# Attention with routed experts on one core: q/k rows loaded over all positions at once, outputs of two head groups packed into 128 rows

## What was changed

Loads of q and k cover all 1024 positions instead of two halves, and one semaphore per group replaces two. After a group is evacuated, the sync engine moves its sums and its four heads' 16 output rows out of ot (now a ring of three) into oc, where two groups fill 128 partitions. Division and projection run on oc: 8 pairs of half sequences instead of 16, two matmuls per output tile instead of four. The output weight is loaded as it lies, and the output bias, which was a row of that weight, is now broadcast and added to x_sb by GpSimd ahead of the combine loop.

```diff
-FINAL = ([("divide", n) for n in range(2 * NG - 2)] + [("project", t) for t in range(QT)]
-         + [("divide", n) for n in range(2 * NG - 2, 2 * NG)] + [("project", t) for t in range(QT, B * QT)])
-BESIDE = 2 * NG - 2 + 3
+FINAL = ([("divide", n) for n in range(NG - 2)] + [("project", t) for t in range(QT)]
+         + [("divide", n) for n in range(NG - 2, NG)] + [("project", t) for t in range(QT, B * QT)])
+BESIDE = NG - 2 + 3
...
-        ot = sb("ot", [P, NG, S])
+        ot = sb("ot", [P, NOT, S])
+        oc = sb("oc", [P, NG // 2, S])
...
-        def load(queue, side, g, half):
+        def load(queue, side, g):
...
-                    src = qkd[0, p0:p0 + 1, g:g + 1, :, :, cols].rearrange("n g d j s -> (g n) d j s")
-                    src = src.broadcast_to([n, HD, HG, CH])
+                    src = qkd[0, p0:p0 + 1, g:g + 1].rearrange("n g d j s -> (g n) d j s")
+                    src = src.broadcast_to([n, HD, HG, S])
...
-                queue.dma_start(dst[HD * t0:HD * (t0 + n), :, cols], src).then_inc(done, DMA)
+                queue.dma_start(dst[HD * t0:HD * (t0 + n), :, :], src).then_inc(done, DMA)
...
+            sp.dma_start(wo_nat[:, :, :], out_w.rearrange("(c p) k -> p c k", p=P)).then_inc(s_wo, DMA)
+            sp.dma_start(ob[:, :], out_b.partition_broadcast(P)).then_inc(s_wo, DMA)
...
-            for oc in range(KC):
-                sp.dma_start(wo_nat[:, oc, :, :, 0:HD].rearrange("p g j d -> p (g j) d"),
-                              out_w[oc * P:(oc + 1) * P, :].rearrange("p (h d) -> p h d", d=HD)).then_inc(s_wo, DMA)
...
+            def move_out(g):
+
+                sp.wait_ge(s_ev, g * 2 + 3)
+                done = s_oc[g % NOT]
+                sp.dma_start(sums[:, 0, g, :], ot[HD::32, g % NOT, :].rearrange("j (c s) -> j c s", s=HG * S // P)
+                             ).then_inc(done, DMA)
+                for j in range(HG):
+                    first = (g % 2 * HG + j) * HD
+                    sp.dma_start(oc[first:first + HD, g // 2, :], ot[32 * j:32 * j + HD, g % NOT, :]).then_inc(done, DMA)
+
             for g in range(NG):
+                if g:
+                    move_out(g - 1)
                 if g + 1 < NG:
                     store_neg(g + 1, (g + 1) % 2)
                 if g + NBUF < NG:
                     sp.wait_ge(s_st, (g + 1) * (HG * NS))
-                    for half in range(2):
-                        for side in range(2):
-                            load(sp, side, g + NBUF, half)
+                    for side in range(2):
+                        load(sp, side, g + NBUF)
 
             for g in range(NG):
+                if g == NG - 1:
+                    move_out(g)
                 sp.wait_ge(s_rec, max(0, g - (NG - 3)) + 1)
...
             for g in range(NBUF):
-                for half in range(2):
-                    for side in range(2):
-                        load(pool, side, g, half)
+                for side in range(2):
+                    load(pool, side, g)
...
+            for q in range(4):
+                rows = x_sb[:, 4 * q:4 * q + 4, :]
+                g_.tensor_tensor(rows, rows, ob[:, :].unsqueeze(1).broadcast_to([P, 4, D]), ALU.add).then_inc(s_ob, 1)
+            pool.wait_ge(s_ob, 4)
             for n in range(3):
                 gather(n)
...
-            def spread_sums(g, spread):
...
-                    o = ot[:, n // 2, n % 2 * CH:(n % 2 + 1) * CH]
+                    o = oc[:, n // 2, n % 2 * CH:(n % 2 + 1) * CH]
                     v.tensor_tensor(o, o, bank(4 + m % 4), ALU.mult).then_inc(s_inv, 1)
...
-                if first and n in (0, QT // 2):
-                    pe.wait_ge(s_first[n // (QT // 2)][0], LOADS * DMA)
+                if first and n == 0:
+                    pe.wait_ge(s_first[0], LOADS * DMA)
...
-                    pe.wait_ge(s_invd[n // 2], 3 * DMA)
+                    for g in (n // 2 * 2, n // 2 * 2 + 1):
+                        pe.wait_ge(s_invd[g], 3 * DMA)
...
-                    for hg in range(H // HG):
-                        ins = te.matmul(bank(4 + m % 4, D), ot[:, n // QT * 4 + hg, n % QT * P:(n % QT + 1) * P],
-                                        wo_t[:, hg, :], start=hg == 0, stop=hg == 3)
+                    for c in range(KC):
+                        ins = te.matmul(bank(4 + m % 4, D), oc[:, n // QT * KC + c, n % QT * P:(n % QT + 1) * P],
+                                        wo_t[:, c, :], start=c == 0, stop=c == KC - 1)
```

More of the change, by code:

```diff
@@ L61 @@
 EARLY = 3
+NOT = 3
 def schedule():
@@ L124, in constants @@
     row = np.concatenate([E - e, (e[None, :] < e[:, None]).ravel(), np.tile(P * e, E), np.repeat(np.arange(NT), E)])
-    sel = (np.arange(P)[None, :] // 32 == np.arange(3 * HG)[:, None] % HG).astype(bf)
+    term = np.arange(6 * HG)
+    sel = (np.arange(P)[None, :] // HD == (term // (3 * HG) * HG + term % HG)[:, None]).astype(bf)
     perm = np.zeros((P, P), np.float32)
@@ L151, in build @@
         x_sb = sb("x_sb", [P, TT, D])
-        wo_t = sb("wo_t", [P, H // HG, D])
+        wo_t = sb("wo_t", [P, KC, D])
+        ob = sb("ob", [P, D])
         ident = sb("ident", [P, P])
         cbf = sb("cbf", [P, 5 * P], BF16)
-        sel = sb("sel", [3 * HG, P], BF16)
+        sel = sb("sel", [6 * HG, P], BF16)
         v_sb = sb("v_sb", [P, NG, QT, HG * HD])
@@ L231, in build @@
                 w_nat = now("w_nat", [P, 6, D])
-                wo_nat = now("wo_nat", [P, KC, H // HG, HG, 32])
+                wo_nat = now("wo_nat", [P, KC, D])
                 pos_t = now("pos_t", [AUXP, 2 * S], BF16)
@@ L241, in build @@
         sums_p = sb("sums_p", [P, 3, NG, HG * S // P], BF16)
-        inv = sb("inv", [3 * HG, NG, S], BF16)
+        inv = sb("inv", [6 * HG, NG // 2, S], BF16)
         qk2 = sb("qk2", [P, 2, HG, S], BF16)
-        ot = sb("ot", [P, NG, S])
+        ot = sb("ot", [P, NOT, S])
+        oc = sb("oc", [P, NG // 2, S])
         q_buf = [qs[:, 0], qs[:, 1], qk2[:, 0], qk3[:, 0]]
@@ L316, in build @@
         s_gad = sem("rows_added")
-        s_first = [[sem(f"first_half{half}_loaded{n}") for n in range(NBUF)] for half in range(2)]
-        s_ld = [[sem(f"half{half}_loaded{n}") for n in range(NBUF)] for half in range(2)]
+        s_first = [sem(f"first_rows_loaded{n}") for n in range(NBUF)]
+        s_ld = [sem(f"rows_loaded{n}") for n in range(NBUF)]
         s_vg = sem("vg_ready")
@@ L330, in build @@
         s_ev = sem("out_evacuated")
-        s_sums = [sem(f"sums_spread{i}") for i in range(3)]
+        s_oc = [sem(f"out_rows_moved{n}") for n in range(NOT)]
+        s_ob = sem("out_bias_added")
         s_invs = sem("inversion_step")
@@ L360, in build @@
         LOADS = 8
+        MOVES = 1 + HG
         SC = HD ** -0.5
-        def load(queue, side, g, half):
+        def load(queue, side, g):
             dst, order = (q_buf, k_buf)[side][g % NBUF], (Q_PARTS, K_PARTS)[side]
-            done = (s_first, s_ld)[g // NBUF][half][g % NBUF]
-            cols = slice(half * CH, (half + 1) * CH)
+            done = (s_first, s_ld)[g // NBUF][g % NBUF]
             for t0, n in ((0, 3), (3, 2), (5, 1)):
@@ L370, in load @@
                 if side == 0:
-                    src = qkd[0, p0:p0 + 1, g:g + 1, :, :, cols].rearrange("n g d j s -> (g n) d j s")
-                    src = src.broadcast_to([n, HD, HG, CH])
-                else:
-                    src = qkd[1, 0:n, g:g + 1, :, :, cols].rearrange("n g d j s -> (g n) d j s")
-                queue.dma_start(dst[HD * t0:HD * (t0 + n), :, cols], src).then_inc(done, DMA)
+                    src = qkd[0, p0:p0 + 1, g:g + 1].rearrange("n g d j s -> (g n) d j s")
+                    src = src.broadcast_to([n, HD, HG, S])
+                else:
+                    src = qkd[1, 0:n, g:g + 1].rearrange("n g d j s -> (g n) d j s")
+                queue.dma_start(dst[HD * t0:HD * (t0 + n), :, :], src).then_inc(done, DMA)
             rows = (N_ALIBI, N_AUX)[side]
-            queue.dma_start(dst[AUX0:AUX0 + rows, :, cols],
-                         auxd[side, g:g + 1, :, 0:rows, cols].rearrange("g j r s -> r (g j) s")
+            queue.dma_start(dst[AUX0:AUX0 + rows, :, :],
+                         auxd[side, g:g + 1, :, 0:rows, :].rearrange("g j r s -> r (g j) s")
                          ).then_inc(done, DMA)
@@ L396, in _ @@
             sp.dma_start(eb[:, :], ebias.partition_broadcast(P)).then_inc(s_c, DMA)
+            sp.dma_start(wo_nat[:, :, :], out_w.rearrange("(c p) k -> p c k", p=P)).then_inc(s_wo, DMA)
+            sp.dma_start(ob[:, :], out_b.partition_broadcast(P)).then_inc(s_wo, DMA)
+            sp.dma_start(wsd[:, :], sd_w).then_inc(s_wo, DMA)
             sp.wait_ge(s_zero, 2)
-            for oc in range(KC):
-                sp.dma_start(wo_nat[:, oc, :, :, 0:HD].rearrange("p g j d -> p (g j) d"),
-                              out_w[oc * P:(oc + 1) * P, :].rearrange("p (h d) -> p h d", d=HD)).then_inc(s_wo, DMA)
[L402 to L406, removed]
```

(52 more changed lines are left out.)

## What the kernel has to compute

```python
xn = layernorm(x)
# attention: b=2, s=1024, H=16, HD=16
q, k, v = split(xn @ qkv_w.T + qkv_b)
scores = einsum('bqhd,bkhd->bhqk', q, k) / sqrt(HD) + slopes * (k_pos - q_pos)
attn = softmax(where(causal, scores, -1e9))
a = einsum('bhqk,bkhd->bqhd', attn, v).reshape(b, s, d) @ out_w.T + out_b
# experts: E=16, top 2 by sigmoid(xn @ gate_w) + expert_bias, weights normalised
f = shared(xn) + sum_e comb[:, e] * (silu(g_e) * u_e @ experts_down[e])
return x + a + f
```

## Where the time went without the edit

| | before |
|---|---|
| median of 3 runs | 525.68 us (520.28 to 526.88) |
| profiled execution, own time | 524.39 us |
| profiled span | 522.6 us |
| mean granted TensorE clock | 0.961 |
| PE busy | 461.2 us (88%) |
| VectorE (DVE) busy | 323.1 us (62%) |
| ScalarE (ACT) busy | 249.6 us (48%) |
| GpSimd (POOL) busy | 198.8 us (38%) |
| moved by DMA | 64.60 MB, mean 124 GB/s |

### One profiled run, no edit

How to read it: one execution, slowest core, us unless ns; L and a number is a source line. 1 busy time by engine, 2 the same in 40 slices (tenths; PEclk the granted TensorE clock), 3 DMA queues, 4 the chain that set the end, 5 groups by cost and what they waited for, 6 DMA issues and landing times.

```text
span 522.6 us, 9031 instructions
## 1 busy us (share of the span) xinstructions
PE 461.2 (88%) x3049; PEld 271.4 (52%) x3050; DVE 323.1 (62%) x610; ACT 249.6 (48%) x567; POOL 198.8 (38%) x239
## 2 busy tenths in 40 slices
PE   4595999646966999996999999999999999999997
PEld 4454788525544666763444344444444444332676
DVE  3869985413433656676767867678586867844232
ACT  2620652112212333332767677676676767678300
POOL 3470777699940000006888888800000000000000
PEclk9799799978889999997999999999999999999999
DMA  8898998799999333424113323221120000010022
GB/s 284 188 403 257 316 324 286 245 164 161 200 190 182 110 118 120 128 80 143 42 45 111 106 87 109 71 75 59 52 79 16 3 3 3 1 13 6 3 90 73
DMA packets 65704, 64.60 MB, mean 124 GB/s; under 512 B 21934, under 2 KB 59538, under 8 KB 65634
## 3 DMA queue, kind: packets, MB, share of 16 engines
q1 hardware_dynamic: 51506, 47.85, 31.0%
q0 software_dynamic: 13056, 15.83, 14.2%
q10 hardware_dynamic: 1104, 0.41, 0.3%
HBM read 37.27 MB, written 27.13 MB: 123 GB/s over the span
## 4 chain that ended last, share of the span: by engine, by line
PE 45%; POOL 24%; DMA 13%; DVE 9%; issue 6%; ACT 2%; SPq 1%; POOLq 0%; DVEq 0%
PE ps L1248 8%; PE ps L1147 7%; PE ps L1234 6%; POOL yg L575 6%; POOL sorted_tokens L542 6%; PE ps L1222 6%; POOL yg L590 6%; PE ps L1268 5%; DMA x_in<-sorted_tokens 5%; POOL x_sb L595 5%; PE ps L1163 4%; DVE mx L970 3%; DMA sorted_outputs<-y_out 3%; DMA ks<-aux_rows 2%; PE ps L1137 2%
## 5 line engine op out<-in xcount | busy, mean ns | idle before, releaser
L718 ACT ACTIVATE pt<-ps 128x512 f32<-128x512 f32 (+3 forms) x384 | 167.3, 493 | 79.0 <-PE ps L1237 54.3
L970 DVE TENSOR_REDUCE mx<-ps 128x1 f32<-128x384 f32 (+6 forms) x189 | 153.5, 862 | 52.9 <-PE ps L1223 51.5
L1248 PE MATMUL ps<-pt,vg 128*32 128x512 f32 (+3 forms) x768 | 71.9, 492 | 0.0
L575 POOL DMA_INDIRECT yg<-sorted_outputs,slot_i x32 | 32.1, 1002 | 94.5 <-DMA sorted_outputs<-y_out 85.7
L1147 PE MATMUL ps<-w_gu,hx 128*128 x192 | 57.8, 428 | 4.3 <-issue 3.0
L1234 PE MATMUL ps<-qs,ks 111*128 111x512 bf16 (+3 forms) x192 | 56.0, 333 | 2.5 <-DMA qs<-nr 1.8
L1234 PE MATMUL ps<-qk 111*128 111x512 bf16 (+3 forms) x192 | 54.9, 329 | 2.2 <-POOL vg L547 0.6
L935 DVE COPY y_out<-ps 128x256 f32<-128x256 f32 x48 | 20.4, 424 | 57.0 <-PE ps L1163 52.2
L1237 PE MATMUL ps<-cbf 128*128 128x128 bf16 x256 | 52.5, 221 | 0.0
L691 ACT ACTIVATE hx<-ps 128x384 f32<-128x384 f32 (+1 forms) x48 | 22.9, 478 | 60.4 <-PE ps L1137 57.7
L1222 PE MATMUL ps<-qk 108*128 108x512 bf16 (+3 forms) x192 | 50.2, 328 | 1.8 <-DVE mx L970 1.3
(11 more groups left out here) (175 smaller groups left out, 736.4 us busy)
## 6 DMA issues: line engine op xcount, KB each, us to landing
sorted_tokens<-y_out SPq DMA_DIRECT2D x12, 512.0 KB, 5.0
qk_parts<-parts SPq DMA_DIRECT2D x16, 384.0 KB, 3.6
x_in<-sorted_tokens SPq DMA_DIRECT2D x48, 128.0 KB, 2.2
sorted_outputs<-y_out SPq DMA_DIRECT2D x48, 128.0 KB, 1.7
w_gu<-e_gu SPq DMA_DIRECT2D x1, 2816.0 KB, 13.3
x_sb<-x SPq DMA_DIRECT2D x4, 512.0 KB, 8.3
w_dn<-e_dn SPq DMA_DIRECT2D x1, 2048.0 KB, 8.6
y<-x_sb SPq DMA_DIRECT2D x16, 128.0 KB, 1.7
```

What stands on the lines that cost most here:

```text
L575: g_.indirect_dma_start(out=yg[:, n % 4, :], out_offset=None, in_=ysd, in_offset=bass.IndirectOffsetOnAxis(ap=slot_i[:, k, t:t + 1], axis= ...
L718: sc.activation(pt[:, s % 4, j, lo:CH], bank(n % 3)[:, lo:CH], ACT.Exp).then_inc(s_exp, 1)
L970: last = v.reduce_max(dst, src, axis=AX.X)
L1248: ins = te.matmul(ps[32 * j:32 * j + 32, OUT_BANK * CH + lo:(OUT_BANK + 1) * CH], vg[:, par, kb, j, :], pt[:, s % 4, j, lo:CH], start=kb = ...
```

## Expected

Transfers were taken to bound the expert tile loop, GpSimd's combine loop to sit on attention's path, and projection to matter at the end. 525.7 - 13 + 11 - 9 - 1 = 513.7 us, likeliest 512, range 499 to 524.

## Timing with the edit

New time over old: 1.0437, so slower.

| | before | after |
|---|---|---|
| median | 524.45 us (520.28 to 528.03, 10 runs) | 546.7 us (544.85 to 550.66, 10 runs) |
| ratio | | 1.0437 (95% interval 1.0397 to 1.0478) |
| profiled span | 522.6 us | 547.8 us |
| mean granted TensorE clock | 0.961 | 0.916 |
| PE busy | 461.2 us | 450.2 us |

The kernel became 22 us slower. Both TensorE and GpSimd were busy for a shorter time, so the loss is waiting. The page's chain of the kernel after (shares of the span) has two things further in front than the chain of before: a landing of k's position rows (5% of the span, 2% before), and the bias adds (L593), which are new.

What follows compares the result with a forecast made beforehand.

Steps and rivals of the forecast that it cites:

- The loads, -13 us forecast: Expert stage: whole-row q/k loads with half as many issues save 16 us, less a little for later first scores: -13 us.
- whole rows free a third of the load queue's time: Expert stage, queue 0 (58.9% of transfer time): a third of its time goes, 0.2 x 80 = 16 us.
- the half sentence: Expert stage: first scores now wait for the whole of group 0, a little off the 16 us, leaving -13 us.
- The bias adds, +11 us forecast: Attention, GpSimd: four 128x1024 adds ahead of the combine loop take 11.5 us at most, all on the path: +11 us.
- The last group and the end, -9 us forecast: Kernel's end: shorter projection -7, rest -2 more; -9 in all because output moves ahead of inverted sums may stall the last group.
- 7 us from the last 32 matmuls that fall away: Final projection: 64 matmuls per sequence become 32; the 64 last ones take 14.1 us, so 7 go.
- 2 from the rest of the end: Last group: way of last sums uncovered by shorter first projection, but eight divisions and some projection less: -2 us.
- the stall of the inverted sums: Last group: moving outputs on the sync queue ahead of the inverted sums may stall it; given as reason for -9 in all.
- The beginning, -1 us forecast: Kernel's beginning: the lighter load of the output weight gives -1 us.
- The strongest way to the other side: Whole kernel: loads bound by bytes, bias adds hold group 3 for 12 us, last group waits for inverted sums: 529 us.

## Afterwards

### Why the prediction was wrong

The prediction was 512 us, in a range of 499 to 524; the kernel took 546.7. The main cause of the slowdown is three new waits around the packing, not the packing. Whole-row loads of q and k held up the expert tiles: with the halves put back alone 10.3 us came back by the medians, 13.5 by the ratios to the kernel before. The issue order on the sync queue held back the inverted softmax sums, which the last division needs: with the order changed alone 9.5 us came back, 12.0 by the ratios. The bias adds stand on GpSimd in front of a loop without slack, in which it adds up the expert outputs (the combine loop): moved into idle time they gave back 5.4 us, 8.1 by the ratios. The intervals leave 4 to 5 us either way on each. With all three undone or moved the kernel took 519.2 us, 0.9853 of before (0.979 to 0.9915). Below, "in the trace" compares stretches of the two profiled runs, whose spans differ by 25.2 us.

**The loads, -13 us forecast, +8.6 us in the trace.** This is the largest failure, and two steps of it failed. The first was the estimate that whole rows free a third of the load queue's time. Its packets fell from 9860 to 5137 between 95 and 175 us, its share of transfer time only from 58.9% to 56.1%; in a stretch filled by loads 260 packets moved 151 GB/s and 836 packets 154 GB/s. The rate did not depend on packet size here, so fewer and longer rows bought nothing. The loads go to 16 to 48 partitions at a time. The Trainium skill's "SBUF — State Buffer", section "Door 1: The DMA port swizzle", says that the rate depends on how many SBUF ports the partitions reach and gives 104 GB/s for partitions 0 to 15 and 196 for 0 to 63 at 1 MiB. No run here changed the partitions, so that this is the limit was not shown.

The second was the half sentence that first scores (the first matmuls of attention, which TensorE does between expert tiles) now wait for the whole of group 0, the first four heads. It was priced as a small deduction, 16 us to 13, and it was the stage's largest wait: 19.0 us where 6.9 were, with the expert tiles behind it in TensorE's program. By 175 us 13 tiles were stored instead of 18, and from there on TensorE was busy for 59.2 of 63 us before and 62.3 after, so it could not catch up. The trace before held the warning: that wait of 6.9 us for the first half already existed, with the transfer engines busy all the time (a share of 1.0 from 110 to 116.4 us). Letting group 0 land alone first cut the wait to 8.7 us but returned only 2.3 us (3.8 by the ratios): the slowest token tile still took 23.0 us to land, against 21.0 in the changed kernel and 13.6 before. So the wait and the crowding share the loss; how much is each one's was not settled.

**The bias adds, +11 us forecast.** Right in place and nearly in size. By the trace they cost 4.6 us at the start of attention and 5.0 us around the copy of v for group 3, which follows the combine loop and holds up TensorE's scores; put alone into the kernel before they cost 7.3 us by the ratio (interval 1.0067 to 1.0211). That the size came out is partly luck, since a path was missing: the delay of the combine loop was foreseen, the hold of VectorE was not, and of the loop's delay of 9.6 us a wait of only 3.5 us for the copy was left (6.2 us in the kernel before with the adds alone). Beside the adds (2.35 us each) a cast took 1.99 us instead of 0.21 and a subtraction 2.33 instead of 0.28.
**The last group and the end, -9 us forecast, +3.2 us in the trace.** The forecast was 7 us from the last 32 matmuls that fall away, and 2 from the rest of the end. The end gained 6.6 us (30.1 to 23.5), but not from these terms: the last matmuls gave 4.8 us (14.05 to 9.22), what was left there of the first sequence's projection 6.9 (12.35 to 5.45), and a wait of 4.95 us for the last sums, which that projection no longer covers, took most of the second away. That the total is near 7 is luck. The step that failed is the stall of the inverted sums behind the moves of outputs on the sync queue. It was named, but the sum held nothing for it (7 and 2 are the 9); it took 7.85 us of waiting, and the last group became 9.8 us longer. It can be read from the program: the move of group 6, the last but one, waits for an evacuation inside the last group, at 487.9 us, then takes five issues of 0.6 us, and everything behind it in the queue waits too, though it was ready at 483.0. Issued first, the sums held up no division in the last group, which then took 33.6 us instead of 43.9.

**The beginning, -1 us forecast.** The lighter load of the output weight gave nothing: the first q/k load started 0.8 us later than before, and in the six traces with the new load of the weight it started at 100.2 to 101.9 us, against 99.6 before.

Of the 25.2 us these stretches hold 22.2; the other 3.0 lie in attention groups other than group 3, 2.0 of them in group 2, and their cause stays open.

The strongest way to the other side had named two of the three causes, with 529 us: bias adds and late sums. It also had loads bound by bytes, which the equal rates bear out. What it lacked was that the expert stage would lose and not only gain nothing.

### What to carry to other kernels

When two loads become one, ask what waits for the half that came first: where an engine's program puts other work behind that wait, one wait for more data holds up all of it, and an engine that is busy from then on does not catch up. A queue that issues in order wants its entries in the order in which they become ready; a move that waits for late work goes behind what is ready. A small addition is free only where its engine is idle with nothing waiting behind it, and its neighbour's operations belong to its price.

### What the runs showed of the hardware beyond expectation

- A transfer rate that did not change with packet size: 154 GB/s with 836 packets and 151 GB/s with 260 in 5 us, both with the transfer engines almost fully busy.
- The slowest token tile of 128 KB took 13.1 to 14.8 us to land beside loads in halves (four traces) and 17.3 to 23.0 us beside loads of whole rows (four traces), where the median tile took 2.1 to 2.4 us.
- GpSimd adds of 128x1024 (2.35 us each) lengthened two small VectorE operations to 1.99 and 2.33 us, as if each waited for one add to end; the same showed in the kernel before with only the adds put in (2.10 and 2.33 us). The reductions of maxima that VectorE read from PSUM beside the next adds were not lengthened: two took 1.27 us, where they took 1.29 before.
- The long waits of TensorE were followed by slower work. In the 37.0 us that held the wait of 3.52 us for the copy of v the granted clock was 0.91, where it was 1.00 in the same stretch before; after the 7.85 us wait 16 weightings took 3.21 us instead of 1.64 to 1.92, and after the 4.95 us wait the last 32 matmuls of the projection took 9.2 us, where 24 without such a wait took 5.45. Right after each of the three the granted clock is 0.50 (356.4 to 360.0, 496.6 to 500.0 and 534 to 540 us), which is 1.2 GHz of 2.4.
